# Attention over heads: rows loaded dense and spread to the block diagonal by ScalarE and GpSimd

**Profile.** The page is one execution under the profiler, slowest core; times in us unless marked ns, Lnnn a source line. Parts: engine busy times, 40 slices in busy tenths (PEclk is TensorE's granted clock), DMA queues, the critical chain, the costliest instruction groups (busy, mean ns, idle before and its releaser), DMA issues. The chain is left out here.

```text
span 5897.3 us, 152617 instructions
## 1 busy us (share of the span) xinstructions
PE 5372.9 (91%) x63724; PEld 3014.8 (51%) x63724; DVE 3882.7 (66%) x7180; ACT 2746.6 (47%) x5442; POOL 893.6 (15%) x699
## 2 busy tenths in 40 slices
PE   6799999999996887899999999987989798979989
PEld 3345555555553564355555555545656454635545
DVE  5799999999992215899999999943234563235422
ACT  1067777777773112377777777761222111112211
POOL 1399830000000112000000000000123100022100
PEclk9799999999998898799999999998999899989989
DMA  6412211010102215101010010003110111136610
GB/s 181 149 51 77 78 50 28 27 31 23 34 6 80 72 45 164 42 20 34 20 34 26 28 30 25 20 21 105 39 39 7 59 43 45 35 83 138 135 55 29
DMA packets 305787, 325.59 MB, mean 55 GB/s; under 512 B 92540, under 2 KB 269948, under 8 KB 296828
## 3 DMA queue, kind: packets, MB, share of 16 engines
q1 hardware_dynamic: 265212, 267.93, 16.1%
q0 software_dynamic: 6624, 33.57, 1.7%
q10 hardware_dynamic: 33312, 14.95, 1.0%
HBM read 204.43 MB, written 111.42 MB: 54 GB/s over the span
## 5 line engine op out<-in xcount | busy, mean ns | idle before, releaser
L410 DVE TENSOR_REDUCE a_piece_max<-a_first_ps 128x1 f32<-128x512 f32 (+3 forms) x4608 | 2686.4, 640 | 269.0 <-PE a_first_ps L274 142.6
L370 ACT ACTIVATE a_exps<-a_second_ps 128x512 f32<-128x512 f32 (+3 forms) x4608 | 2254.9, 567 | 910.4 <-PE a_second_ps L274 549.9
L274 PE MATMUL a_first_ps<-a_k_rows,a_q_rows 96*32 96x512 bf16 (+3 forms) x18432 | 1895.6, 372 | 72.5 <-SPq L251 50.5
L274 PE MATMUL a_second_ps<-a_q_rows,a_k_rows 98*32 98x512 bf16 (+3 forms) x18432 | 1881.4, 363 | 10.9 <-ACT a_exps L370 10.7
L318 PE MATMUL a_acc_ps<-a_exps,a_v_cols 128*32 128x512 f32 (+3 forms) x9216 | 1192.7, 557 | 0.5 <-ACT a_exps L370 0.5
L274 PEld LDWEIGHTS a_second_ps<-a_q_rows,a_k_rows 98*32 98x32 bf16 x18432 | 687.1, 96 | 636.5 <-ACT a_exps L370 269.7
L274 PEld LDWEIGHTS a_first_ps<-a_k_rows,a_q_rows 96*32 96x32 bf16 x18432 | 666.0, 96 | 641.5 <-DVE a_piece_max L410 315.9
L1101 PE MATMUL f_up_ps<-f_xt,f_wi 128*128 128x512 f32 x896 | 406.9, 597 | 6.3 <-DMA f_bias_out<-in_L_ffn_down_bias_dram 6.3
L955 POOL MEMSET m_spread<- 16x256 f32 x2 | 0.6, 302 | 2640.9 <-POOLq L2299 2640.9
L1112 PE MATMUL f_y_ps<-f_wd,f_act_t 128*128 128x256 f32 x1792 | 392.1, 379 | 0.0
L318 PEld LDWEIGHTS a_acc_ps<-a_exps,a_v_cols 128*32 128x32 f32 x9216 | 331.9, 110 | 71.6 <-ACT a_exps L370 1.2
(11 more groups left out here) (229 smaller groups left out, 4771.2 us busy)
## 6 DMA issues: line engine op xcount, KB each, us to landing
v_cols<-p_v_tiles SPq DMA_DIRECT2D x16, 1024.0 KB, 5.2
f_raw<-x SPq DMA_DIRECT2D x32, 512.0 KB, 4.5
a_v_cols<-v_cols SPq DMA_DIRECT2D x30, 512.0 KB
q_parts<-p_parts SPq DMA_DIRECT2D x32, 384.0 KB, 5.0
k_parts<-p_parts SPq DMA_DIRECT2D x32, 384.0 KB, 2.6
x<-f_y SPq DMA_DIRECT2D x24, 512.0 KB, 3.2
a_q_rows<-q_parts SPq DMA_DIRECT2D x30, 384.0 KB
a_k_rows<-k_parts SPq DMA_DIRECT2D x30, 384.0 KB
```

Source lines behind the costliest of these rows:

```text
L274: done = pe.matmul(out[c:c + 32], left[:, c:c + 32], right, start=start, stop=stop, tile_position=(0, c))
L370: nc.scalar.activation(exps[:, t % NE, start:BANK], second_ps[:, t % NS, start:BANK], ACT.Exp, scale=HD ** -0.5).then_inc(exp_ready, 1)
L410: nc.vector.reduce_max(piece_max[:, qt, piece:piece + 1], first_ps[:, slot, 0:width], AX.X).then_inc(first_read, 1)
```

**Old kernel.**

| what | value |
|---|---|
| time, median of 3 runs | 5899.27 us |
| profiled execution: its time, its span | 5899.2 us, 5897.3 us |
| busy over the span: PE, DVE, ACT, POOL | 91%, 66%, 47%, 15% |
| matmuls of scores, first and last start | 5303.0 and 5584.6 us |
| stretch 5443 to 5478 us: PE, DVE, ACT, POOL busy | 33.39, 17.70, 8.69, 8.62 us |
| the same stretch: granted TensorE clock, DMA share | 0.95, 0.80 |
| LDWEIGHTS from `q_block` / from `exps_t`, median | 147 / 126 ns |
| MATMUL of scores / of results, median | 414 / 395 ns |
| the two memsets of `k_block` and `v_block` | 6.94 and 6.93 us |

**Computes.**

```python
q = x @ Wq + bq
kv = (x @ Wdown + bdown) @ Wup + bup
q = q.reshape(B, T, H, Dh)
kv = kv.reshape(B, T, H, 2 * Dh)
k, v = jnp.split(kv, 2, axis=-1)
q = apply_rope(q)
k = apply_rope(k)
att = jnp.einsum('bthd,btgd->bthg', q, k) / jnp.sqrt(jnp.float32(Dh))
att = jax.nn.softmax(att, axis=-1)
out = jnp.einsum('bthg,btgd->bthd', att, v)
out = out.reshape(B, T, D)
return out @ Wout + bout
```

**Patch.** The loads no longer write into the zeroed blocks. They bring the 8 tokens dense into `q_rows`, `k_rows` and `v_rows`, one tile each. Per chunk ScalarE copies the queries and writes `k_block` in 8 pieces, each `k_rows` times a column of `of_token` (1 on the partitions of one token, 0 elsewhere); GpSimd writes `v_block` in 8 pieces the same way. The blocks now have the group outermost, so that the 128 columns of a group are contiguous; the spreads read their rows with the group outermost too. The loads of a chunk wait for the spread of the chunk before in place of its matmuls. The loads keep their number and size.

```diff
@@ -1662,8 +1663,10 @@
         rot_a, rot_b = st.sb("rot_a", [P, 2, CHUNK]), st.sb("rot_b", [P, 2, CHUNK])
         rotated = st.sb("rotated", [P, 2, CHUNK])
         v_cols = st.sb("v_cols", [P, 2, CHUNK])
-        q_block = st.sb("q_block", [P, 2 * H, GROUPS])
-        k_block, v_block = st.sb("k_block", [P, TOKENS, H, GROUPS]), st.sb("v_block", [P, TOKENS, HD, GROUPS])
+        q_rows, k_rows, v_rows = (st.sb(f"{c}_rows", [P, H, GROUPS]) for c in "qkv")
+        q_block = st.sb("q_block", [P, GROUPS, 2 * H])
+        k_block, v_block = st.sb("k_block", [P, GROUPS, TOKENS, H]), st.sb("v_block", [P, GROUPS, TOKENS, HD])
+        of_token = st.sb("of_token", [P, TOKENS])
         scores, exps = st.sb("scores", [P, 2, CHUNK]), st.sb("exps", [P, 2, CHUNK])
         exps_t, attended = st.sb("exps_t", [P, 2, CHUNK]), st.sb("attended", [P, 2, CHUNK])
         row_max, row_sum = st.sb("row_max", [P, 2, 4 * TOKENS]), st.sb("row_sum", [P, 2, 4 * TOKENS])
@@ -1683,6 +1686,7 @@
         values_stored = [st.sem("values_stored0"), st.sem("values_stored1")]
         qk_loaded, values_loaded = [st.sem(f"qk_loaded{i}") for i in range(2)], [st.sem(f"values_loaded{i}") for i in range(2)]
         scores_ready, max_made, shifted, exp_made = st.sem("scores_ready"), st.sem("max_made"), st.sem("shifted"), st.sem("exp_made")
+        keys_spread, values_spread = st.sem("keys_spread"), st.sem("values_spread")
         sum_made, over_made = st.sem("sum_made"), st.sem("over_made")
         turn_ready, turn_copied = st.sem("turn_ready"), st.sem("turn_copied")
         result_ready, result_read = st.sem("result_ready"), st.sem("result_read")
@@ -1708,6 +1712,7 @@
 
         TURNS = [("e", 0), ("e", 1), ("e", 2), ("o", 0), ("e", 3), ("o", 1), ("o", 2), ("o", 3)]
         CHANGED = TOKENS * DMA
+        SPREADS = TOKENS + 1
         block = ctx.enter_context(nc.Block())
 
         def chunk(n):
@@ -1762,19 +1767,19 @@
                 for b in range(2):
                     sp.wait_ge(rotation_stored[n % 2][b], (n // 2 + 1) * 2 * DMA)
                 if n:
-                    sp.wait_ge(scores_ready, n * BLOCKS)
+                    sp.wait_ge(keys_spread, n * SPREADS)
                 for i in range(TOKENS):
                     rows = slice(i * HD, (i + 1) * HD)
-                    sp.dma_start(q_block[rows, 0:H, :], by_dim(q_dram, n, i)).then_inc(qk_loaded[n % 2], DMA)
-                    sp.dma_start(k_block[rows, i, :, :], by_dim(k_dram, n, i)).then_inc(qk_loaded[n % 2], DMA)
+                    sp.dma_start(q_rows[rows], by_dim(q_dram, n, i)).then_inc(qk_loaded[n % 2], DMA)
+                    sp.dma_start(k_rows[rows], by_dim(k_dram, n, i)).then_inc(qk_loaded[n % 2], DMA)
 
             def load_values(n):
                 sp.wait_ge(values_stored[n % 2], (n // 2 + 1) * 2 * DMA)
                 if n:
-                    sp.wait_ge(result_ready, n * BLOCKS)
+                    sp.wait_ge(values_spread, n * TOKENS)
                 for i in range(TOKENS):
                     s0 = n * CHUNK + i * GROUPS
-                    sp.dma_start(v_block[i * H:(i + 1) * H, i, :, :],
+                    sp.dma_start(v_rows[i * H:(i + 1) * H],
                                  v_dram.rearrange("(g d) s -> g d s", d=HD)[:, :, s0:s0 + GROUPS]
                                  ).then_inc(values_loaded[n % 2], DMA)
 
@@ -1796,7 +1801,6 @@
             store_angles()
             load_tables(0)
             load_tables(1)
-            sp.wait_ge(constants_set, 4)
             for it in range(-2, CHUNKS + 1):
                 if 0 <= it - 1:
                     load_results(it - 1)
@@ -1804,7 +1808,6 @@
                     load_residual(it)
                 if 0 <= it + 1 < CHUNKS:
                     load_queries_keys(it + 1)
-                if 0 <= it + 1 < CHUNKS:
                     load_values(it + 1)
                 if 2 <= it + 4 < CHUNKS:
                     load_raw(it + 4)
@@ -1821,13 +1824,25 @@
             pool.memset(latent[LATENT:LATENT + 1, :, :], 1.0).then_inc(constants_set, 1)
             pool.wait_ge(constants_set, 1)
             front.power(pool, chunk(0))
-            pool.memset(q_block[:, H:2 * H, :], 0.0).then_inc(constants_set, 1)
-            pool.memset(k_block[:, :, :, :], 0.0).then_inc(constants_set, 1)
+            pool.memset(q_block[:, :, H:2 * H], 0.0).then_inc(constants_set, 1)
+            pool.memset(of_token[:, :], 1.0).then_inc(constants_set, 1)
             pool.wait_ge(constants_set, 3)
+            pool.affine_select(out=of_token[:, :], in_=of_token[:, :], compare_op=ALU.is_ge, fill=0.0, base=0,
+                               pattern=[[-HD, TOKENS]], channel_multiplier=1).then_inc(constants_set, 1)
+            pool.wait_ge(constants_set, 4)
+            pool.affine_select(out=of_token[:, :], in_=of_token[:, :], compare_op=ALU.is_ge, fill=0.0, base=HD - 1,
+                               pattern=[[HD, TOKENS]], channel_multiplier=-1).then_inc(constants_set, 1)
+            pool.wait_ge(constants_set, 5)
             front.power(pool, chunk(1))
-            pool.memset(v_block[:, :, :, :], 0.0).then_inc(constants_set, 1)
-            pool.wait_ge(constants_set, 4)
             pool.wait_ge(w_loaded, W_LOADS)
+
+            def spread_values(n):
+                pool.wait_ge(values_loaded[n % 2], (n // 2 + 1) * CHANGED)
+                if n:
+                    pool.wait_ge(result_ready, n * BLOCKS)
+                for i in range(TOKENS):
+                    pool.tensor_scalar(v_block[:, :, i, :], v_rows[:, :, :].rearrange("p d g -> p g d"),
+                                       of_token[:, i:i + 1], None, ALU.mult).then_inc(values_spread, 1)
 
             def add_rotated(n, r):
                 done = 4 * n + r
@@ -1851,6 +1866,8 @@
                 pool.wait_ge(biased, 2 * n + 2)
 
             for it in range(-2, CHUNKS):
+                if it == 0:
+                    spread_values(0)
                 if it + 2 < CHUNKS:
                     add_rotated(it + 2, 0)
                     add_rotated(it + 2, 1)
@@ -1861,6 +1878,8 @@
                     add_rotated(it + 2, 3)
                 if 2 <= it + 3 < CHUNKS:
                     front.power(pool, chunk(it + 3))
+                if 1 <= it + 1 < CHUNKS:
+                    spread_values(it + 1)
 
         @block.tensor
         def _(pe):
@@ -1892,21 +1911,22 @@
             def scores_of(n, b):
                 at = n * BLOCKS + b
                 if b == 0:
-                    pe.wait_ge(qk_loaded[n % 2], (n // 2 + 1) * 2 * CHANGED)
+                    pe.wait_ge(constants_set, 5)
+                    pe.wait_ge(keys_spread, (n + 1) * SPREADS)
                 if at >= 2:
                     pe.wait_ge(shifted, at - 1)
                 for i in range(4):
                     for j in range(4):
                         group = j * QUADS + b * 4 + i
-                        done = pe.matmul(score_ps[32 * j:32 * j + 32, at % 2, i * P:(i + 1) * P], q_block[:, :, group],
-                                         k_block[:, :, :, group].rearrange("p t g -> p (t g)"), start=True, stop=True,
+                        done = pe.matmul(score_ps[32 * j:32 * j + 32, at % 2, i * P:(i + 1) * P], q_block[:, group, :],
+                                         k_block[:, group].rearrange("p t g -> p (t g)"), start=True, stop=True,
                                          tile_position=(0, 32 * j))
                 done.then_inc(scores_ready, 1)
 
             def results_of(n, b):
                 at = n * BLOCKS + b
                 if b == 0:
-                    pe.wait_ge(values_loaded[n % 2], (n // 2 + 1) * CHANGED)
+                    pe.wait_ge(values_spread, (n + 1) * TOKENS)
                 pe.wait_ge(turn_copied, n * len(TURNS) + TURNS.index(("e", b)) + 1)
                 if at:
                     pe.wait_ge(result_read, at)
@@ -1915,7 +1935,7 @@
                         group = j * QUADS + b * 4 + i
                         done = pe.matmul(result_ps[32 * j:32 * j + 32, i * P:(i + 1) * P],
                                          exps_t[:, at % 2, i * P + 32 * j:i * P + 32 * j + 32],
-                                         v_block[:, :, :, group].rearrange("p t d -> p (t d)"), start=True, stop=True,
+                                         v_block[:, group].rearrange("p t d -> p (t d)"), start=True, stop=True,
                                          tile_position=(0, 32 * j))
                 done.then_inc(result_ready, 1)
 
@@ -2055,6 +2075,17 @@
                                    turned_ps[:, :].rearrange("p (q j h) -> p q j h", q=4, j=4)[:, :, :, 0:H]
                                    ).then_inc(turn_copied, 1)
 
+            def spread_keys(n, pieces):
+                if pieces[0] == 0:
+                    act.wait_ge(constants_set, 5)
+                    act.wait_ge(qk_loaded[n % 2], (n // 2 + 1) * 2 * CHANGED)
+                    if n:
+                        act.wait_ge(scores_ready, n * BLOCKS)
```

(23 more changed lines are left out.)

**Forecast.** TensorE was taken to set the pace, with ScalarE's copies delaying it: +15 us over six chunks, +17 at the first spread, about +10 in chunk 6, 4 back, sum +38, lowered to +26: 5925 us, range 5872 to 5965.

**Effect.** Slower: a run takes 2.3% more time than it did.

The changed kernel took 6031.4 us (median of 4, 6023.71 to 6033.21) against 5898.7 us before: a ratio of 1.0226, 95% interval 1.0214 to 1.0238. It is 133 us slower, where +26 us and a range up to 5965 us were forecast.

The account below looks back on a forecast made before the run.

Parts of the forecast that it names:

- The eight spreads of GpSimd a chunk "just hidden": GpSimd's eight spreads of the values in each chunk were taken as just hidden behind other work, adding no time.
- Scores and results halve when their columns lie side by side: In TensorE's blocks of scores and results, 32 matmuls should take half of 2.07 us, losing 0.85 us a block.
- "about 6 us" exposed: Of 6.8 us saved on a chunk's eight blocks of scores and results, about 6 us would shorten the chunk.
- 4 us were forecast: The last chunk, which has no projections beside it, was to give 4 us back.
- "The eight chunks take 35.2 us each.": Length of each attention chunk before the change, with TensorE's matmuls filling 33 of every 35 us.
- ScalarE's spread at 1.9 us, and the delay that it makes: Nine ScalarE copies a chunk, 1.9 us each, 17 us in all, stand between the third and last turned copy.
- 17 us forecast: The first spread by ScalarE stands alone ahead of the first scores and adds 17 us.
- 22 us forecast: ScalarE's stretch from the third to the last turned copy would take some 22 us instead of 16.
- 15 us, 2.6 us each: Six chunks with projections beside them would each take about 38 us, 2.6 us more, 15 us in all.
- the sum of +38 us: All forecast terms of the attention stage together, before a share for a cheaper spread: 38 us slower.
- The share for a cheaper spread: Allowance for ScalarE's strided reads possibly costing less than assumed; it lowered the forecast from +38 to +26 us.
- the forecast's way to the other side, 5885 us: ScalarE's strided reads cost nothing, a spread takes 1.06 us, a chunk 30.5 us; a faster kernel was given 0.27.

**Why the prediction was wrong.**

The forecast was 26 us slower, and the kernel came out 133 us slower. The main cause of the loss is GpSimd's spread of the values. Eight instructions of 3.74 us, 29.7 us a chunk, have to fit between the last results of one chunk and the first of the next. Before the change that gap was 20.4 us (5457.4 to 5477.7 us):

```profile
5455.45 1.93 PE L1916 MATMUL a_result_ps<-a_v_block,a_exps_t 128*32 128x128 f32 x32
...
5477.74 1.94 PE L1916 MATMUL a_result_ps<-a_v_block,a_exps_t 128*32 128x128 f32 x32
```

With the change it became 32.8 us (5518.8 to 5551.6 us), of which the spreads fill all but the first 3.1 us:

```profile
5517.74 1.08 PE L1936 MATMUL a_result_ps<-a_v_block,a_exps_t 128*32 128x128 f32 x32
...
5551.64 1.93 PE L1936 MATMUL a_result_ps<-a_v_block,a_exps_t 128*32 128x128 f32 x32 [8.30 <-POOL a_v_block L1844]
```

From the first scores on TensorE waited 71.4 us in total for them. With that spread cut to one group of 64 the kernel took 5952.3 us, and with the values loaded directly 5953.7 us, against 6031.4 us. ScalarE's spreads of queries and keys are the second cause: with GpSimd's cut they cost 81 us, with it in full 35 us.

- **The eight spreads of GpSimd a chunk "just hidden".** This step failed: the forecast put their cost at nothing. It named neither the length of a spread nor the gap. A row of the kernel before would have warned: GpSimd's addition of two packed tiles of 1,024 elements took 2.35 us (the mean of 32, below), so that eight such instructions alone take 19 us and the stride comes on top. Measured, the term is +79 us on top of ScalarE's and not zero. The Trainium skill, "GPSIMD Engine Reference", section "Performance pitfalls for Q7 kernels", gives kernels on GpSimd's cores about half as much time again per element where the read step is over 8 bytes. The direction agrees; here it was a third more, 3.74 against 2.84 us.

```profile
L1227 POOL TENSOR_TENSOR s_phi_sum<-s_phi_sum,s_phi 128x1024 f32<-128x1024 f32 x32 | 75.2, 2351 | 130.5 <-DVE s_phi L1339 130.5
```

- **The clock was left out.** The prediction had no term for it. Behind a wait of 8.29 us the granted clock was 0.50 for 9 us, and six groups of matmuls from 5493.6 us on took 1.12 to 1.94 us each, where the same groups took 0.66 to 1.08 us at full clock. Over 50 us stretches it was 0.73 to 0.77 where it had been 0.95 and more. For that reason the matmul busy time of the span hardly fell (5372.9 to 5364.4 us) although a block of scores or results takes half the time at full clock. Its size can be read from two traces with the same packed matmuls, from the first scores to the last results. With both spreads cut to one group TensorE was busy 221 of 261 us at a mean granted clock of 0.92; in the changed kernel 267 of 410 us at 0.75. So about 46 of the 149 us more are matmuls that ran longer, and about 103 us are time in which TensorE stood idle. No run held the clock while the waits stayed, and the blocks of the one kernel hold mostly zeros, so this is a reading and not a test.
- **Scores and results halve when their columns lie side by side.** This was right: a block of scores went from 2.07 to 1.08 us, a matmul from 414 to 273 ns. The Trainium skill, "SBUF — State Buffer", section "Door 1: The DMA port swizzle", tells of 16-byte lines that want at least two accesses each for full bandwidth. A stride of 256 bytes gives them one, and the trace agrees in direction.
- **Of the 6.8 us a chunk that the faster scores and results save, "about 6 us" exposed.** Somewhat too large. With both spreads cut to one group a projecting chunk fell by 5.2 us, the last two chunks gave nothing back where 4 us were forecast, and the kernel fell by 28 us. Part went into longer waits for the copy behind ScalarE's store issues (19.1 us in total against 11.3 us). Another part went into a wait that the forecast did not have: ScalarE now waits for the loads of queries and keys in the middle of its order, 6.8 us in the last chunk, and TensorE then waited 6.3 us for the copy behind it.
- **"The eight chunks take 35.2 us each."** A misreading. The distance from the first to the last scores was divided by eight, over two kinds of chunk. The six that project took 40.5 us each (so a stretch of 35 us is less than a chunk), the last two 46.8 us together. It did little harm, as only differences went into the sum, but it hid that the last two have no projections beside which a spread could run. There the changed kernel lost 35.3 us, a quarter of the whole loss, in two chunks of eight.
- **ScalarE's spread at 1.9 us, and the delay that it makes.** The mechanism was right, and the term somewhat too small. The spread took 2.07 us, and the first spread held TensorE for 17.9 us ahead of the first scores (17 us forecast). The stretch between the third and last turned copy grew from 16.6 to 25.9 us (22 us forecast), part of it a wait for loads. With GpSimd's spread cut to one group, so that ScalarE's stood alone, the start of the stage grew by 17.9 us (17 forecast), the six projecting chunks by 22.7 us, 3.8 us each (15 us, 2.6 us each), and the last two by 11.3 us (6 us). That is 52 us where the sum, which had nothing else in it, said +38 us. The kernel took 56 us more than before.
- **The share for a cheaper spread.** The sum of +38 us was lowered to +26 us for the case that a strided read costs ScalarE nothing. It costs it 0.9 us of 2.07: read in order, the same spread took 1.14 us. The allowance went the wrong way, and so fell the forecast's way to the other side, 5885 us, in which a spread would take 1.06 us.

**What to carry to other kernels.**

Price every instruction that a change adds on every engine, the idle ones too, and compare the sum with the gap between the last reader of its single buffer and the next, not with the engine's idle share: GpSimd was 15% busy and still became the bound. Packing the columns did not do away with the stride but moved it: TensorE had read with it before (414 against 273 ns a matmul), and now ScalarE and GpSimd do, at 0.9 us a spread. What TensorE gained (28 us) was paid nearly sixfold (160 us). An instruction that waits for a load, put in the middle of an engine's fixed order, holds up all that stands behind it. And here a wait of TensorE cost more than its length: behind 8.29 us of it the matmuls ran for 9 us at a granted clock of 0.50.

**What the runs showed of the hardware.**

One price for a strided 4-byte element turned up on two engines, with the writes left as they were. A read with a stride of 256 bytes added 0.93 us per 1,024 elements on ScalarE (1.14 to 2.07 us) and 0.90 us on GpSimd (2.84 to 3.74 us), about 0.9 ns an element.

VectorE slows beside GpSimd. Its normalisation of 256 elements took 0.41 us in the median before, and 1.49 us while GpSimd spreads the values. The line of the kernel with GpSimd's spread in full and ScalarE's cut:

```profile
L594 DVE TENSOR_SCALAR a_normed<-a_raw,a_moments,a_inverse x32: 395/1492/2154, 5226.7 to 5564.3; 128x256 f32<-128x256 f32 x32
```

With GpSimd's spread cut instead, it is back:

```profile
L594 DVE TENSOR_SCALAR a_normed<-a_raw,a_moments,a_inverse x32: 395/412/1359, 5221.5 to 5526.1; 128x256 f32<-128x256 f32 x32
```

It is the overlap that counts, and not the spreads in themselves. With the queries and keys loaded directly, GpSimd's spreads ran in full, at 3.70 us, but from the first scores on they started only after the normalisation was done, and its median was 0.41 us again:

```profile
L594 DVE TENSOR_SCALAR a_normed<-a_raw,a_moments,a_inverse x32: 394/408/7086, 5233.2 to 5580.7; 128x256 f32<-128x256 f32 x32
```

The kernel before had a case as well: four of them took 8.84 us beside the 6.93 us memset of `k_block`. VectorE's operations that read PSUM kept their times (0.69 us). The Trainium skill, "GPSIMD Engine Reference", section "Key points", says that GpSimd shares its SBUF interfaces with VectorE and contends with some of its instructions; these rows agree. From the first scores on TensorE waited 10.7 us in total for these normalised tiles in the changed kernel and 0.2 us before, so it is a small part of the loss.
